# Moving weight and tile loads of the routing stage into the last softmax group of an attention and mixture-of-experts kernel

### Which function is being tuned?

```python
# after softmax attention, for every token: h = its attention output, x1 = its residual input
x2 = x1 + h @ Wo.T
xn = x2 * rsqrt(mean(x2 * x2) + eps) * w_ln2
logits = xn @ Wr.T                                   # 8 experts
top_logits, top_idx = top_k(logits, 2)
probs = softmax(top_logits)
y = sum over the two chosen experts e of
    probs[e] * (silu(xn @ Wg[e].T) * (xn @ Wu[e].T)) @ Wd[e].T
out = layernorm(x1 + x2 + y)
```

### What does the change do?

- The output matrix `wo` with its two parts, the raw gate and up matrices of expert 0 and the buffers of routing's first two tiles get places in the memory of stack set 0, which is free in the last softmax group.
- In the last group, ScalarE issues one load ahead of each of pairs 1 to 12: four pieces of `wo` (256 KB each), four of the gate and four of the up matrix (512 KB each). SP issues the first two tiles (hT and x1) after pair 12. Ahead of pairs 16 to 19, ScalarE rounds one piece of `wo` and VectorE subtracts it.
- Routing begins with its constants and tiles 2 and 3; the down matrix is issued in four pieces on ScalarE in steps 4, 6, 8 and 10.
- The experts split the up matrix ahead of the first tile.
- The last tile of the last expert has its own list, shares and product (`last_ids`, `last_share`, `last_y`). Its list and shares no longer wait for the add before; its add does, on GpSimd.
- The first group's stack loads of chunks 1 to 3 share one semaphore for the four heads.

```diff
@@ softmax_plan
+        if last and 1 <= p <= 3 * KT:
+            plan.append(("ahead", p - 1))
+        if last and p == 3 * KT:
+            plan.append(("tiles",))
+        if last and 4 * KT <= p < 5 * KT:
+            plan.append(("split", p - 4 * KT))
         for kind in ORDER:
@@ Program
+    def load_ahead(self, eng, n, loaded):
+        if n < KT:
+            eng.dma_start(self.wo[:, n, :], self.ins["L0_ffn_WoT"][n * P:(n + 1) * P, :]).then_inc(loaded, 16)
+            return
+        m, k = (n - KT) // KT, (n - KT) % KT
+        to, of = expert_matrix(self, ("L0_ffn_WgT", "L0_ffn_WuT")[m], m, 0)
+        eng.dma_start(to[:, k], of[:, k]).then_inc(loaded, 16)
@@ softmax_attention, SP
+                        elif item[0] == "tiles":
+                            sp.wait_ge(hT_stored[0], 16 * (2 * G - 1))
+                            for o in range(2):
+                                sp.dma_start(g.hT_ahead[o], g.hT.rearrange("(k p) t -> p k t", p=P)[:, :, o * P:(o + 1) * P]).then_inc(tiles_ahead, 16)
+                                sp.dma_start(g.x1_ahead[o], g.x1[o * P:(o + 1) * P, :]).then_inc(tiles_ahead, 16)
...
+                sp.wait_ge(tiles_ahead, 64)
@@ softmax_attention, TensorE
-                                    pe.wait_ge(g.first_loaded[q % NQ][j], 16 * STACK_LOADS)
+                                    pe.wait_ge(g.first_loaded[q % NQ][j], 16 * STACK_LOADS * (HG if q % NQ else 1))
@@ softmax_attention, ScalarE
+                        elif item[0] == "ahead":
+                            reach(act, scores_done, n, UNITS, 0)
+                            g.load_ahead(act, item[1], wo_loaded if item[1] < KT else raw_ahead)
+                        elif item[0] == "split":
+                            act.wait_ge(wo_loaded, 16 * KT)
+                            nc.scalar.copy(g.wo_hi[:, item[1], :], g.wo[:, item[1], :]).then_inc(wo_hi_ready, 1)
...
+                act.wait_ge(raw_ahead, 16 * 2 * KT)
@@ softmax_attention, VectorE
+                        elif kind == "split":
+                            dve.wait_ge(wo_hi_ready, q + 1)
+                            nc.vector.tensor_tensor(g.wo_lo[:, q, :], g.wo[:, q, :], g.wo_hi[:, q, :].bitcast(F32),
+                                                    ALU.subtract).then_inc(wo_lo_ready, 1)
@@ route, SP
-                for k in range(KT):
-                    sp.dma_start(wo[:, k, :], g.ins["L0_ffn_WoT"][k * P:(k + 1) * P, :]).then_inc(wo_loaded[k], 16)
-                load(0, 0)
                 sp.dma_start(ident[:], g.ins["c_ident"]).then_inc(consts, 16)
...
-                for o in range(1, BUFS):
+                for o in range(2, BUFS):
                     load(0, o)
@@ route, ScalarE
                     nc.scalar.copy(xnT[:], psX[:]).then_inc(xT_ready, 1)
+                    if o in DOWN_AT:
+                        k = DOWN_AT.index(o)
+                        to, of = expert_matrix(g, "L0_ffn_WdT", 2, 0)
+                        act.dma_start(to[:, k], of[:, k]).then_inc(g.raw_loaded[2], 16)
...
-                for n, name in enumerate(("L0_ffn_WgT", "L0_ffn_WuT", "L0_ffn_WdT")):
-                    act.dma_start(*expert_matrix(g, name, n, 0)).then_inc(g.raw_loaded[n], 16)
-                for k in range(KT):
-                    act.wait_ge(wo_loaded[k], 16)
-                    nc.scalar.copy(wo_hi[:, k, :], wo[:, k, :]).then_inc(wo_hi_ready, 1)
                 split(0, 0)
@@ experts, GpSimd
                 def last(e, i, t, more):
...
+                        shares(t - 1, last_ids, last_share)
+                        hold(pool, y_added, 16 * t, pool_gate)
+                        add(t - 1, last_ids, last_y)
@@ experts, ScalarE
+                    if more:
+                        act.wait_ge(y_added, 16 * (t + 1))
                     with nc.allow_non_contiguous_dma(reason="two numbers a row"):
-                        act.dma_start(done_ids[:], g.ids[bass.ds(e * CAP + i * P, P), :]).then_inc(done_ids_loaded, 16)
+                        act.dma_start((done_ids if more else last_ids)[:], g.ids[bass.ds(e * CAP + i * P, P), :]).then_inc(done_ids_loaded, 16)
@@ experts, ScalarE and VectorE
                 split(0, 0)
+                split(0, 1)
                 split_x(1)
-                split(0, 1)
                 split(0, 2)
```

More of the change, by code:

```diff
@@ L130, in place_stacks @@
     def place_stacks(self, nc, ctx):
-        self.q_st = [self.stacks(nc, ctx, "q0"), None]
-        self.k_st = [self.stacks(nc, ctx, "k0"), None]
+        with ExitStack() as stacks:
+            self.q_st = [self.stacks(nc, stacks, "q0"), None]
+            self.k_st = [self.stacks(nc, stacks, "k0"), None]
+        self.place_after_stacks(nc, ctx)
         self.sa_ident = ctx.enter_context(nc.sbuf_tensor("sa_ident", [P, P], F32))
@@ L1221, in group @@
                     for item in plan:
+                        if item[0] == "tiles":
+                            continue
                         kind, q = item[:2]
@@ L1425, in route @@
         zeros = sb("zeros", [P, E])
-        x1 = [sb(f"x1_{b}", [P, E]) for b in range(BUFS)]
-        hT = [sb(f"hT{b}", [P, KT, P]) for b in range(BUFS)]
+        x1 = g.x1_ahead + [sb(f"x1_{b}", [P, E]) for b in range(2, BUFS)]
+        hT = g.hT_ahead + [sb(f"hT{b}", [P, KT, P]) for b in range(2, BUFS)]
         hT_hi = sb("hT_hi", [P, KT, P], F32R)
@@ L1457, in route @@
         consts = sem("consts_loaded")
-        wo_loaded = [sem(f"wo_loaded{k}") for k in range(KT)]
-        wo_hi_ready = sem("wo_hi_ready")
-        wo_lo_ready = sem("wo_lo_ready")
         set_up = sem("set_up")
@@ L1500, in route @@
         SET_UP = 4
+        DOWN_AT = (4, 6, 8, 10)
         def run(eng, front, step):
@@ L1660, in _ @@
                 nc.vector.memset(zeros[:], 0.0).then_inc(set_up, 1)
-                for k in range(KT):
-                    dve.wait_ge(wo_hi_ready, k + 1)
-                    nc.vector.tensor_tensor(wo_lo[:, k, :], wo[:, k, :], wo_hi[:, k, :].bitcast(F32), ALU.subtract).then_inc(wo_lo_ready, 1)
                 def split(n, o):
@@ L1959, in last @@
                 def last(e, i, t, more):
-                    shares(t - 1)
                     if more:
+                        shares(t - 1)
                         rows(t + e + 3)
-                    add(t - 1)
-                    if not more:
+                        add(t - 1)
+                    else:
+                        shares(t - 1, last_ids, last_share)
+                        hold(pool, y_added, 16 * t, pool_gate)
+                        add(t - 1, last_ids, last_y)
                         hold(pool, y_added, 16 * (t + 1), pool_gate)
@@ L2046, in split @@
                 def split(e, n):
-                    act.wait_ge(raw_loaded[n], 16 * (e + 1))
+                    if n == 2:
+                        act.wait_ge(raw_loaded[n], 16 * (e + KT))
+                    elif not isinstance(e, int) or e:
+                        act.wait_ge(raw_loaded[n], 16 * e)
                     for k in range(PIECES):
@@ L2098, in last @@
                         split(e + 1, 0)
-                    ids(e, i - 1, t - 1)
+                    ids(e, i - 1, t - 1, more)
                     if more:
                         split(e + 1, 1)
-                    out(t - 1)
+                    out(t - 1, more)
                     if more:
@@ L2243, in build @@
         g = Program(nc, ctx, ins, out)
-        with ExitStack() as stacks:
-            g.place_stacks(nc, stacks)
-            with ExitStack() as projections:
-                g.place_stage(nc, projections)
-                linear_attention(nc, g)
-                softmax_inputs(nc, g)
-            softmax_attention(nc, g)
+        g.place_stacks(nc, ctx)
+        with ExitStack() as projections:
+            g.place_stage(nc, projections)
+            linear_attention(nc, g)
+            softmax_inputs(nc, g)
+        softmax_attention(nc, g)
         g.clear_semaphores(nc)
```

53 lines of the change are left out of this document (35 added, 18 removed).

### What does the profiler show before the change?

How to read it: one execution, slowest core, us unless ns; L and a number is a source line. 1 busy time by engine, 2 the same in 40 slices (tenths; PEclk the granted TensorE clock), 3 DMA queues, 4 the chain that set the end, 5 groups by cost and what they waited for, 6 DMA issues and landing times. The chain is left out here.

```text
span 1945.4 us, 30637 instructions
## 1 busy us (share of the span) xinstructions
PE 1754.5 (90%) x10240; PEld 1255.6 (65%) x10241; DVE 983.1 (51%) x2149; ACT 753.3 (39%) x1378; POOL 716.5 (37%) x654
## 2 busy tenths in 40 slices
PE   6999997997999999999999478699999999999990
PEld 5888876995444444444443166487878878878780
DVE  5666565223777786776771168414244244241424
ACT  3322223331246565565555333324244144241411
POOL 2511222241247576676676336221222122121220
PEclk9999997997689999999998789799999999999995
DMA  6111113675013123132000376234242442424215
GB/s 218 50 49 49 48 33 105 208 214 153 17 52 79 31 78 74 29 86 64 20 12 7 124 237 166 92 89 151 39 158 42 156 156 43 156 39 155 33 28 183
DMA packets 126771, 181.23 MB, mean 93 GB/s; under 512 B 30570, under 2 KB 64106, under 8 KB 126538
## 3 DMA queue, kind: packets, MB, share of 16 engines
q1 hardware_dynamic: 87520, 101.35, 17.6%
q0 software_dynamic: 15888, 26.31, 7.3%
q10 hardware_dynamic: 23274, 52.47, 7.3%
HBM read 127.97 MB, written 52.09 MB: 93 GB/s over the span
## 5 line engine op out<-in xcount | busy, mean ns | idle before, releaser
L1336 POOL TENSOR_TENSOR sa_pair_sum<-sa_probs 128x512 f32<-128x512 f32 (+1 forms) x320 | 367.3, 1168 | 213.6 <-ACT sa_probs L1308 211.7
L1308 ACT ACTIVATE sa_probs<-sa_psS 128x512 f32<-128x512 f32 (+1 forms) x640 | 323.2, 563 | 276.7 <-PE sa_psS L1256 138.0
L1239 PE MATMUL sa_psM<-stack_k,stack_q 96*128 96x512 f32 (+3 forms) x640 | 277.2, 449 | 18.6 <-DVE sa_piece_max L1370 7.7
L1370 DVE TENSOR_REDUCE sa_piece_max<-sa_psM 128x1 f32<-128x512 f32 x384 | 249.1, 681 | 85.3 <-PE sa_psM L1239 84.3
L1256 PE MATMUL sa_psS<-stack_q,stack_k 97*128 97x512 f32 (+1 forms) x640 | 250.0, 399 | 8.6 <-DMA stack_q<-sa_shift 6.3
L1239 PEld LDWEIGHTS sa_psM<-stack_k,stack_q 96*128 96x128 f32 x640 | 129.0, 204 | 131.3 <-DVE sa_piece_max L1370 51.7
L2134 DVE TENSOR_TENSOR ex_inner<-ex_gate,ex_psU 128x512 f32<-128x512 f32 x72 | 49.1, 687 | 216.4 <-PE ex_psU L192 213.8
L1277 PE MATMUL sa_psO<-sa_probs,sa_v 128*32 128x512 f32 (+1 forms) x1280 | 153.6, 601 | 3.1 <-ACT sa_values L1315 2.7
L1942 POOL DMA_INDIRECT ex_share<-shares_dram,ex_done_ids x36 | 35.6, 988 | 318.8 <-DMA ex_done_ids<-ids_dram 311.4
L1366 DVE CUSTOM_DVE_ANT_0 sa_masked<-sa_psM,mask 128x128 bf16<-128x128 f32 (+3 forms) x256 | 121.0, 480 | 54.9 <-PE sa_psM L1239 51.6
L1256 PEld LDWEIGHTS sa_psS<-stack_q,stack_k 97*128 97x128 f32 x640 | 124.1, 195 | 38.2 <-ACT sa_probs L1308 14.8
(11 more groups left out here) (248 smaller groups left out, 3484.8 us busy)
## 6 DMA issues: line engine op xcount, KB each, us to landing
raw_g<-L_ffn_WgT_in ACTq DMA_DIRECT2D x8, 2048.0 KB
raw_u<-L_ffn_WuT_in ACTq DMA_DIRECT2D x8, 2048.0 KB
raw_d<-L_ffn_WdT_in ACTq DMA_DIRECT2D x8, 2048.0 KB
stack_k<-k_hi_dram SPq DMA_DIRECT2D x48, 128.0 KB
stack_q<-q_hi_dram SPq DMA_DIRECT2D x96, 64.0 KB
la_x<-L_attn_x_in SPq DMA_DIRECT2D x16, 256.0 KB, 2.8
la_x_res<-L_attn_x_in SPq DMA_DIRECT2D x16, 256.0 KB, 2.8
x_dram<-la_x SPq DMA_DIRECT2D x16, 256.0 KB, 2.0
```

The source lines that it names most:

```text
L1239: ins = nc.tensor.matmul(bank[:, 0:width], q_st[own][j][0:R, tile * P:(tile + 1) * P], k_st[own][j][0:R, p * QB:p * QB + width], start=Tru ...
L1308: nc.scalar.activation(probs[i % 2][j][:, r, first:QB], psS[u % NB][:, first:QB], ACT.Exp, scale=SCALE).then_inc(probs_ready, 1)
L1336: nc.gpsimd.tensor_tensor(pair_sum[i % 2][j][:, first:QB], probs[i % 2][j][:, 0, first:QB], probs[i % 2][j][:, 1, first:QB], ALU.add).then ...
L1370: nc.vector.reduce_max(piece_max[:, j, t, p:p + 1], psM[at % TAKES % NB][:, 0:width], AX_X).then_inc(max_taken, 1)
```

### How fast was the old version?

| | |
|---|---|
| median of 3 runs | 1940.97 us (1939.86 to 1941.26) |
| the profiled execution | 1947.34 us |
| its span, first to last instruction | 1945.4 us |
| TensorE matmuls busy | 1754.5 us, 90% |
| VectorE, ScalarE, GpSimd busy | 51%, 39%, 37% |
| mean granted clock of TensorE | 0.944 of full speed |
| TensorE by slice | 9 nearly throughout; 4 and 7 in the 23rd and 24th of 40 slices, 6 in the 26th |
| moved by the DMA engines | 181.23 MB, mean 93 GB/s |

### Faster or slower?

Change in run time: -1.2%.

| | before | after |
|---|---|---|
| median | 1940.41 us (1939.61 to 1941.26, 4 runs) | 1917.18 us (1916.19 to 1919.42, 4 runs) |
| profiled execution | 1947.34 us | 1917.21 us |
| its span | 1945.4 us | 1915.4 us |
| mean granted clock | 0.944 | 0.954 |

The measured ratio of the times is 0.9878, 95% interval 0.9865 to 0.989. The medians lie 23.2 us apart (ratio 0.9880), where 20.3 were forecast. The two profiled spans differ by 30.0 us, as the one of before was 6.9 us above its median. So the terms are read from the places that the change touches, and kernels with parts of it undone are needed for the rest.

What follows compares the result with a forecast made beforehand. TensorE was taken as busy everywhere except mainly a hole from softmax into routing, waiting on loads. Terms -20.5 + 2.2 + 1.9 - 3.9 = -20.3 us from the 1940.97 median gave 1920.7 us, range 1916 to 1924.

Steps and rivals of the forecast that it cites:

- routing's first tiles: Passage from softmax into routing: with weights split and two tiles in place, sum 1 comes 20.5 us earlier.
- twelve issues: Last softmax group, pairs 1 to 12: loads issued on ScalarE's queue cost 0, at most 5.2 us if all uncovered.
- four roundings: Pairs 16 to 19 of the last group: ScalarE's roundings cost 2.2 us (0 to 2.5); VectorE's subtractions are free.
- down matrix in routing: Inside routing: four issues on ScalarE at 0.43 us each cost 0, at most 1.7 us.
- start of the experts: Up matrix split before the first tile: the tile's remainder and TensorE slip, 1.9 us lost (0 to 1.9).
- last tile: End of the experts: the share is ready early, scaling follows the last matmul, 3.9 us gained (3.4 if the gather queues).
- the constants: Start of routing: six small loads on SP land at 1107.8, before sum 0 needs them at 1109.3, hidden by 1.5 us.
- the rival's place: Routing's sum 0: SP issues the constants as slowly as before, sum 0 is 8.2 us later, 1928.9 us; chance 0.10.
- The clock of tile 1: Routing's second tile: 5.5 us at 1.2 GHz taken; at full clock this halves and the gain is 23.2 us.
- GpSimd's adds are held up: Pairs 16 to 19: each subtraction passes 0.69 us on to TensorE's sums, 2.8 us for four, 1923.5 us; chance 0.06.
- The rival that ends slower: Last group: ScalarE's issues block, 4.67 us each before exponentials, twelve cost 56 us, 1977 us; chance 0.03.
- Loads late: End of the softmax stage: it waits for loads landing late, the passage is as before, 1941 us; chance 0.03.

Runs made afterwards that it cites:

- second profile: The changed kernel, unchanged, run and profiled again beside the other kernels: 1915.87 us, ratio to before 0.9897, span 1908.9 us.
- roundings early: Changed kernel with ScalarE's four output-matrix roundings ahead of pairs 7 to 10 and VectorE's subtractions ahead of pairs 12 to 15 of the last group: ratio to before 0.9873.
- three edits together: Changed kernel with experts' first tile split before the up matrix, output-matrix roundings and subtractions moved earlier, VectorE's first sum before its constants wait: 1910.79 us, ratio 0.9871.
- matrix in routing: Changed kernel with the output matrix loaded and split in routing again, expert weights and two tiles still ahead: a single run, 1923.71 us.
- tiles in routing: Changed kernel with the first two tiles loaded in routing again, all weights still ahead: ratio to before 0.9904.
- last tile shared: Changed kernel without the last tile's own buffers; its list, shares and product use the common ones and wait for the add before: ratio to before 0.9912.
- tile ahead of the up matrix: Changed kernel with the old order at the experts' start, first tile split before the up matrix on ScalarE and VectorE: ratio to before 0.9876.

### Why was the prediction right, and where it was not?

The time, 1917.18, lies 3.5 us below the forecast and inside its range. Term by term:

| term | forecast | trace |
|---|---|---|
| routing's first tiles | -20.5 (-23.2 with tile 1 at full clock) | -21.3, -23.2 |
| twelve issues | 0 (to 5.2) | +0.2 |
| four roundings | +2.2 | +2.0 |
| down matrix in routing | 0 | routing steps 5.03 us in the mean, 5.05 before |
| shared semaphores of the first group | 0 | first group 180.0 and 179.2 us, 183.1 and 180.1 before |
| start of the experts | +1.9 | +1.7 |
| last tile | -3.9 (-3.4) | -3.9 at the scaling, -3.4 to -3.7 at the final norm |
| sum | -20.3 | about -21 to -23 |

**The step that failed is the constants.** I had them landed 5.2 us after the stage's start, hidden by 1.5 us; they came 6.9 us after it (6.4 in the second profile), and VectorE's wait for the ids table, which I named as a sign of being wrong, ended last ahead of sum 0. Both of its parts were undersized: SP's six issues took 3.6 us, not 2.6 (the router matrix alone 1.17), and the last transfer 3.3 us to land, not 2.5. It is the rival's place, but not its price: sum 0 was 0.6 us late instead of 8.2, because the expert weights were gone; put back, they made it 9.9. In the eight profiles with this passage it was late by 0.1 to 1.7 us.

**The clock of tile 1** I left open between two values, and took the low one. Both appear, and they go with the pause ahead of the tile (last section). By my own sum that pause was 1.5 us, and in every run with such a pause the clock stayed high; in the first profile the late constants made it 2.0, and the clock was low for most of the tile. Two errors cancelled there, and that the first profile came so near is luck: with the constants on time (roundings early) sum 1 came 11.5 us after the stage's start, where my choice of the low clock had it at 14.1.

**The roundings** cost what ScalarE's burst showed. VectorE's subtractions took 1.62 us there instead of 0.69, beside GpSimd's additions. By the Trainium skill, "SBUF — State Buffer", section "Who interferes with whom", a VectorE instruction with two SBUF inputs and a GpSimd instruction that reads SBUF wait for each other; the trace agrees with that here. The addition behind a subtraction was held as well, 1.67 us instead of 1.28:

```profile
1059.43 1.67 POOL L1386 TENSOR_TENSOR sa_pair_sum<-sa_probs 128x512 f32<-128x512 f32 x1
```

These 0.4 us lay inside GpSimd's slack: each pair was longer by the 0.51 of the rounding alone, so the price of the rival "GpSimd's adds are held up" didn't occur.

**The twelve issues** were free, but my reason was too wide: "the queue works ahead of the engine" holds for one issue behind running exponentials, not for several. The rival that ends slower had the right mechanism. Its price of 4.67 us per issue didn't occur in any run; 0.3 to 0.45 per issue at four in a row did. *Loads late* didn't occur: the next stage began 5.5 us after the start of the last hT multiplication, 5.6 before.

**The experts' start** came as worked out; part of its 1.7 us is given back at once in some profiles, where the lower clock ends sooner (the first up matmul came 0.7 us later than before in the first profile, 1.7 in the second).

The forecast left 2.9 us of the median's gain unexplained. The passage holds 0.8 to 2.7 of them; the rest, up to some 2 us, is of the order of one such stretch of low clock (1.6 us), and I can't attribute it.

### What carries over to other kernels?

When several transfers that meet in one wait are taken out of a passage, ask for the smallest one that is left: here six small tables set the next wait, and its 0.6 us came with 1.5 us more of a lower clock; a VectorE sum placed ahead of the wait no longer depends on them, though what that is worth was not shown. Spread loads over the steps of a bound loop one at a time; the same bytes in four issues a step cost all that the change had gained. Work that is moved into another stage should go where its engine has slack in that stage: roundings while VectorE bounds, subtractions while ScalarE does.

### What did the runs show that I had not expected?

**The pause before tile 1 and the clock in it.** The pause is the idle time ahead of tile 1's first matmul, the second number how long tile 1's twelve matmuls then took. With a pause of 1.48 to 1.54 us (three edits together; roundings early; matrix in routing; tiles in routing) they took 3.02 to 3.04 us, with 1.66 (after, second profile) 3.04. With 2.03 (after, first profile) 4.58, with 2.13 (last tile shared) 4.59, with 3.06 (tile ahead of the up matrix) 5.46, and with 3.95 in the kernel before 5.46; in the other five runs 2.04 to 11.2 stand with 4.57 to 5.20. The first matmul of tile 1 in the second profile of after, then with the tile ahead of the up matrix:

```profile
1099.73 0.47 PE L212 MATMUL ro_psO<-wo_lo,ro_hT_hi 128*128 128x512 f32 x1 [1.66 <-DVE ro_hT_lo L1715]
```

```profile
1111.19 0.77 PE L212 MATMUL ro_psO<-wo_lo,ro_hT_hi 128*128 128x512 f32 x1 [3.06 <-DVE ro_hT_lo L1715]
```

What sets the pause is how late the constants make sum 0: it follows tile 0's last matmul by 0.1 us with the roundings early (pause 1.50), by 0.27 in the second profile of after (1.66), by 0.63 in the first (2.03) and by 1.67 with the tile ahead of the up matrix (3.06). In the first profile of after the rows show the fall of the clock itself, three matmuls in:

```profile
1105.52 0.39 PE L213 MATMUL ro_psO<-wo_hi,ro_hT_hi 128*128 128x512 f32 x1
1105.74 0.39 PE L214 MATMUL ro_psO<-wo_hi,ro_hT_lo 128*128 128x512 f32 x1
1105.98 0.54 PE L212 MATMUL ro_psO<-wo_lo,ro_hT_hi 128*128 128x512 f32 x1
1106.31 0.63 PE L213 MATMUL ro_psO<-wo_hi,ro_hT_hi 128*128 128x512 f32 x1
```

0.39 us is the 2.4 GHz level, 0.63 the 1.2 GHz one. So 0.6 us of lateness went with 1.5 us of slower matmuls (4.58 against 3.04). No run set the pause alone: the three edits together have the same pause as the roundings early without the moved sum. That the pause, and nothing else of these runs, sets the clock is likely but not shown.

**A queue's issue time and a transfer's landing are separate prices.** Beside 4 MB of weights SP issued six constants as fast as without them (3.2 us, 3.6 in the changed kernel), and the last one landed 13.4 us later instead of 3.3. SP's issues themselves were slow only where both came together, the weights under way and seven or eight transfers ahead on SP's own queue (5.68 us, and 4.67 in the kernel before); the matrix ahead on that queue without the weights left them at 0.72 or less. Which limit that is stays open.
